# Dense attention kernel: the negative maxima copied by ScalarE and split by GpSimd, the sums over values in halves, the first weight products at another place

## The diff under test

- The transposed negative maxima of a group are copied out of PSUM by ACT into a new tile `nm_f` at the start of step 3 (`take_negmax`), which frees the bank; POOL then makes the three parts from `nm_f` (`split_negmax`), between its splits of queries and keys. DVE does nothing for them any more.
- `sum_values` handles half of the 512 query columns at a time. The eight pieces stand in steps 0, 1, 2, 3 (two), 4, 5 and 6, and none in step 7. ACT copies the sums out after step 6 instead of step 5.
- The four chunks of `first_values` move from ahead of the loop into steps 6 and 7 of group 1 of the first sequence, through ACT's two banks, and ACT copies them.

```diff
@@ -109,6 +109,7 @@
         negmax = sb("negmax", [128, H, NT])
+        nm_f = sb("nm_f", [4 * NT, 128])
         nm_rest = sb("nm_rest", [4 * NT, 128])
@@ -141,7 +142,7 @@
         s_stack = [sem(f"a_stacked{g}") for g in range(H // 4)]
-        s_nmp = sem("a_negmax_split")
+        s_nmf, s_nmc, s_nmp = sem("a_negmax_taken"), sem("a_negmax_chain"), sem("a_negmax_split")
         s_nscr = sem("a_negmax_in_dram")
@@ -155,8 +156,8 @@
         ND, NA, NM = 7 + H * NT + 1, 2 + 4 * H + 2, 2 * G
-        CH = 2 + 2 * G + G + 1
-        A_SCORED = B * (2 + 4 * H) + 2 * (B - 1)
+        CH = 2 + G + 1
+        A_SCORED = B * (2 + 4 * H) + 2 * (B - 1) + 4
         A_LOWER = A_SCORED - 4 * H // 2
@@ -191,7 +192,7 @@
-        values_at = (1, 2, 4, 5)
+        values_at = ((0,), (1,), (2,), (3, 4), (5,), (6,), (7,), ())
@@ -285,16 +286,38 @@
+            def split_negmax(b, g):
+                pool.wait_ge(s_nmf, G * b + g + 1)
+                if not (isinstance(b, int) and (b, g) == (0, 0)):
+                    pool.wait_ge(s_nscr, 16 * (G * b + g))
+                done = 3 * (G * b + g)
+                pool.sem_inc(s_waited, 1)
+                nc.gpsimd.tensor_copy(nm_part[:, 0, :], nm_f[:]).then_inc(s_nmc, 1)
+                pool.wait_ge(s_nmc, done + 1)
+                nc.gpsimd.tensor_tensor(nm_rest[:], nm_f[:], nm_part[:, 0, :], ALU.subtract).then_inc(s_nmc, 1)
+                pool.wait_ge(s_nmc, done + 2)
+                pool.sem_inc(s_waited, 1)
+                nc.gpsimd.tensor_copy(nm_part[:, 1, :], nm_rest[:]).then_inc(s_nmc, 1)
+                pool.wait_ge(s_nmc, done + 3)
+                nc.gpsimd.tensor_tensor(nm_part[:, 2, :], nm_rest[:], nm_part[:, 1, :], ALU.subtract).then_inc(s_nmp, 1)
+
             def body(b, old, cur, new):
+                if old:
+                    split_negmax(b - 1, G - 1)
                 if new:
                     split(pool, nc.gpsimd, b + 1, 0)
+                if cur:
+                    split_negmax(b, 0)
+                if new:
                     split(pool, nc.gpsimd, b + 1, 1)
                 if cur:
+                    split_negmax(b, 1)
                     pool.wait_ge(s_vnext, b + 1)
...
                     nc.gpsimd.tensor_copy(V[:, :, :, 0:HD], v_next[:]).then_inc(s_v, 1)
+                    split_negmax(b, 2)
                 if isinstance(b, int) and b == B:
@@ -377,18 +400,19 @@
-            def sum_values(b, g, t, written):
-
-                if t == 0:
+            def sum_values(b, g, t, half, written):
+
+                if t == 0 and half == 0:
                     if g == 0:
...
                     pe.sem_inc(s_scored, 1)
+                q = slice(S // 2 * half, S // 2 * half + S // 2)
                 for h in range(4):
-                    last = nc.tensor.matmul(ps_pv[32 * h:32 * h + 32, :], V[:, t, 4 * g + h, :], P[:, g % 2, h, t, :],
-                                            start=t == 0, stop=t == NT - 1, skip_group_check=True)
-                if t == NT - 1:
+                    last = nc.tensor.matmul(ps_pv[32 * h:32 * h + 32, q], V[:, t, 4 * g + h, :], P[:, g % 2, h, t, q],
+                                            start=t == 0 and half == 0, stop=t == NT - 1, skip_group_check=True)
+                if t == NT - 1 and half == 1:
                     last.then_inc(pv_full, 1)
@@ -440,8 +464,6 @@
                     project_q_or_k(k, n, copied)
-            for chunk in range(4):
-                local.first_values(chunk, bank_d()).then_inc(d_full, 1)
             pe.wait_ge(s_const, 4)
@@ -467,8 +489,12 @@
                             local.project_qk(g, j // 2)
-                        if j in values_at and values:
-                            sum_values(bv, gv, values_at.index(j), exps_written)
+                        if values:
+                            for piece in values_at[j]:
+                                sum_values(bv, gv, piece // 2, piece % 2, exps_written)
+                        if isinstance(b, int) and b == 0 and (g, j) in ((1, 6), (1, 7)):
+                            for chunk in (2 * j - 12, 2 * j - 11):
+                                local.first_values(chunk, bank_a()).then_inc(a_full, 1)
                         if new and old:
@@ -505,7 +531,7 @@
         def scalar(act, local):
-            ua = Uses(NA)
+            ua, um = Uses(NA), Uses(NM)
             act.sem_inc(a_free, 2)
@@ -516,6 +542,15 @@
                 nc.scalar.copy(xT[:], full()[:]).then_inc(a_free, 1)
+
+            def take_negmax(b, g):
+                n, _ = um.next()
+                act.wait_ge(m_full, n + 1)
+                if not (isinstance(b, int) and (b, g) == (0, 0)):
+                    act.wait_ge(s_nmp, G * b + g)
+                nc.scalar.copy(nm_f[:], ps_m[0:4 * NT, 0:128]).then_inc(m_free, 1)
+                act.wait_ge(m_free, n + 2)
+                act.sem_inc(s_nmf, 1)
@@ -529,18 +564,28 @@
                     there = (old, cur)
-                    exps, values = there[g >= 2], there[g >= 3]
-                    (_, ge), (bv, gv) = group(b, g, 2), group(b, g, 3)
+                    exps, values, taken = there[g >= 2], there[g >= 3], there[g >= 1]
+                    (_, ge), (bv, gv), (bm, gm) = group(b, g, 2), group(b, g, 3), group(b, g, 1)
                     for j in range(8):
                         i, u = j // 2, j % 2
+                        if j == 3 and taken:
+                            take_negmax(bm, gm)
+                        if j == 7 and values:
+                            um.next()
                         if exps:
...
                             local.first_guess(0)
-                        if j == values_at[-1] and values:
+                        if values_at[j] and values_at[j][-1] == 7 and values:
                             act.wait_ge(pv_full, G * bv + gv + 1)
                             nc.scalar.copy(pv_sb[:], ps_pv[:]).then_inc(pv_free, 1)
+                        if isinstance(b, int) and b == 0 and (g, j) in ((1, 6), (1, 7)):
+                            for chunk in (2 * j - 12, 2 * j - 11):
+                                local.first_values(chunk, full()).then_inc(a_free, 1)
+                            if j == 7:
+                                act.wait_ge(a_free, ua.now() + 2)
+                                local.first_values_taken()
                         if new and old:
@@ -562,7 +607,7 @@
-            turns(act, body, [ua])
+            turns(act, body, [ua, um])
@@ -617,17 +662,6 @@
-            def split_negmax(b, g):
-
-                ps = full_m()
-                if not (isinstance(b, int) and (b, g) == (0, 0)):
-                    dve.wait_ge(s_nscr, 16 * (G * b + g))
-                then(nc.vector.tensor_copy(nm_part[:, 0, :], ps[0:4 * NT, 0:128]))
-                nc.vector.tensor_tensor(nm_rest[:], ps[0:4 * NT, 0:128], nm_part[:, 0, :], ALU.subtract).then_inc(m_free, 1)
-                dve.wait_ge(m_free, um.now() + 1)
-                then(nc.vector.tensor_copy(nm_part[:, 1, :], nm_rest[:]))
-                nc.vector.tensor_tensor(nm_part[:, 2, :], nm_rest[:], nm_part[:, 1, :], ALU.subtract).then_inc(s_nmp, 1)
-
             def divide(g):
@@ -667,16 +701,12 @@
                     rotate(1, k, n)
-            for chunk in range(4):
-                local.first_values(chunk, full()).then_inc(d_free, 1)
-            dve.wait_ge(d_free, ud.now() + DB)
-            local.first_values_taken()
...
                     split, values = there[g >= 1], there[g >= 3]
-                    (bm, gm), (_, gv) = group(b, g, 1), group(b, g, 3)
+                    _, gv = group(b, g, 3)
                     for j in range(8):
@@ -698,7 +728,7 @@
                         if j == 2 and split:
-                            split_negmax(bm, gm)
+                            um.next()
                         if new and old:
@@ -1392,6 +1422,12 @@
                 return ps_g[n % NG]
+
+            def first_values(chunk, ps):
+                return nc.scalar.copy(M[0][:, 4 * chunk:4 * chunk + 4, :], ps[:].rearrange("p (h n) -> p h n", h=4))
+
+            def first_values_taken():
+                act.sem_inc(m0_taken, 1)
@@ -1539,6 +1575,7 @@
             part.squares, part.first_guess, part.slot = squares, first_guess, slot
+            part.first_values, part.first_values_taken = first_values, first_values_taken
             dense.scalar(act, part)
@@ -1550,12 +1587,6 @@
                     nc.vector.tensor_copy(mask[:, k], mask_f[:, k:k + 1, :].broadcast_to([128, 8, 2 * W])).then_inc(s_initv, 1)
-
-            def first_values(chunk, ps):
-                return nc.vector.tensor_copy(M[0][:, 4 * chunk:4 * chunk + 4, :], ps[:].rearrange("p (h n) -> p h n", h=4))
-
-            def first_values_taken():
-                dve.sem_inc(m0_taken, 1)
@@ -1721,7 +1752,7 @@
             part = Kept()
-            part.constants, part.first_values, part.first_values_taken = constants, first_values, first_values_taken
+            part.constants = constants
```

## The program it belongs to

```python
# b = 4, s = 512, d_model = 128, 16 heads of 8
query = heads(ct_q @ Wu_q_w + Wu_q_b) + heads(_rope(ct_q @ Wq_r_w + Wq_r_b, cos, sin))
key = heads(ct_kv @ Wu_k_w + Wu_k_b) + heads(_rope(x @ Wk_r_w + Wk_r_b, cos, sin))
value = heads(ct_kv @ Wu_v_w + Wu_v_b)
attn = jnp.einsum('bhqd,bhkd->bhqk', query, key) / scale
attn = jax.nn.softmax(attn, axis=-1)
out = jnp.einsum('bhqk,bhkd->bhqd', attn, value)
x = layernorm(x + out @ Wo_w + Wo_b)
...
# then DEPTH = 6 times
x = attn_layer(shift_tokens(x), Wqkv[i], q_scale[i], k_scale[i], Wo[i]) + x
x = ffn_layer(shift_tokens(x), ln_g[i], ln_b[i], W1[i], b1[i], W2[i], b2[i]) + x
```

## Baseline

| | |
|---|---|
| time, median of 3 runs | 1829.92 us (1823.69 to 1832.15) |
| the profiled execution: its own time | 1833.0 us |
| its span in the profile | 1831.2 us |
| mean granted clock of PE | 0.975 |
| PE, DVE, ACT, POOL busy | 1736.3, 1684.0, 1334.8, 1212.4 us |
| chain that ended last | PE 62%, DVE 21%, ACT 6%, issue 5%, POOL 3%, DMA 1% |

### One profiled run, no edit

One profiled execution on the slowest core, in us unless ns is written; L12 is line 12 of the kernel. 1 busy time (PEld: TensorE's weight loads), 2 busy tenths in 40 slices (PEclk: granted clock), 3 DMA queues, 4 the chain that ended last, 5 costly groups with the idle time before them and its releaser, 6 DMA issues.

```text
span 1831.2 us, 49096 instructions
## 1 busy us (share of the span) xinstructions
PE 1736.3 (95%) x19999; PEld 1009.7 (55%) x20000; DVE 1684.0 (92%) x1540; ACT 1334.8 (73%) x2554; POOL 1212.4 (66%) x894
## 2 busy tenths in 40 slices
PE   7999997779999999999999999999999999999997
PEld 3233332446666656666666566666666666666665
DVE  6787886999999999999999999999999999999974
ACT  0465674767788778877887788778877887888753
POOL 3011114969698777877777877769877788777741
PEclk8699999899999999999999999999999999999999
DMA  5121211000011001110011010101100110001000
GB/s 167 53 62 46 63 39 37 7 11 16 13 48 42 17 9 33 48 42 9 18 28 47 13 43 16 28 12 49 42 16 9 32 48 16 9 18 28 14 13 24
DMA packets 61559, 58.87 MB, mean 32 GB/s; under 512 B 12912, under 2 KB 52016, under 8 KB 61344
## 3 DMA queue, kind: packets, MB, share of 16 engines
q1 hardware_dynamic: 61344, 55.83, 10.6%
HBM read 32.80 MB, written 4.39 MB: 20 GB/s over the span
## 4 chain that ended last, share of the span: by engine, by line
PE 62%; DVE 21%; ACT 6%; issue 5%; POOL 3%; DMA 1%; SPq 0%; DVEq 0%; POOLq 0%; ACTq 0%
PE ps_o L1237 11%; PE ps_g L1181 10%; PE ps_g L1225 9%; PE ps_s L1212 6%; PE ps_g L1190 4%; DVE rot L1623 4%; DVE ss L1601 4%; PE ps_g L1269 3%; PE ps_s L372 3%; PE ps_f L1283 3%; PE ps_o L389 3%; PE ps_g L367 3%; DVE ss_max L1575 2%; DVE PT L1591 2%; DVE den L1583 2%
## 5 line engine op out<-in xcount | busy, mean ns | idle before, releaser
L1058 POOL TENSOR_TENSOR rsin<-qk,scaled_tab 128x1024 f32<-128x1024 f32 x192 | 457.7, 2406 | 18.0 <-PE ps_s L372 13.5
L1181 PE MATMUL ps_g<-wqk,xs 128*128 128x512 f32 x768 | 405.0, 610 | 18.5 <-ACT qk L1405 11.0
L1237 PE MATMUL ps_o<-zT,M 128*128 128x256 f32 x1504 | 342.6, 381 | 0.0
L1452 ACT COPY zT<-ps_g 128x512 f32<-128x512 f32 x384 | 196.4, 597 | 182.2 <-PE ps_g L1225 182.2
L1237 PEld LDWEIGHTS ps_o<-zT,M 128*128 128x128 f32 x1504 | 284.8, 191 | 69.2 <-issue 33.5
L1190 PEld LDWEIGHTS ps_g<-ident,rot 128*128 128x128 f32 x1536 | 190.9, 142 | 215.6 <-issue 148.8
L1082 POOL TENSOR_TENSOR Pl<-Pl,rden_l 128x1024 f32<-128x1024 f32 x96 | 184.5, 1922 | 163.3 <-DVE rcos L1616 140.8
L1405 ACT COPY qk<-ps_g 128x512 f32<-128x512 f32 x376 | 225.3, 599 | 69.8 <-PE ps_g L1181 59.3
L1190 PE MATMUL ps_g<-ident,rot 128*128 128x128 f32 x1536 | 231.5, 274 | 10.7 <-ACT xnT L1476 10.0
L1616 DVE TENSOR_TENSOR rcos<-rcos,rsin 128x2048 f32<-128x2048 f32 x96 | 221.7, 2310 | 12.0 <-POOL rsin L1058 2.2
L1609 DVE TENSOR_TENSOR rcos<-qk,scaled_tab 128x2048 f32<-128x2048 f32 x96 | 223.8, 2331 | 9.7
(11 more groups left out here) (165 smaller groups left out, 2754.3 us busy)
## 6 DMA issues: line engine op xcount, KB each, us to landing
wqk<-in_wqk SPq DMA_DIRECT2D x24, 256.0 KB, 4.0
xs<-xF SPq DMA_DIRECT2D x168, 32.0 KB, 1.9
Q<-q_parts SPq DMA_DIRECT2D x48, 96.0 KB
K<-k_parts SPq DMA_DIRECT2D x48, 96.0 KB
xw<-xw SPq DMA_DIRECT2D x96, 48.0 KB, 1.9
wvT<-in_wvT SPq DMA_DIRECT2D x6, 512.0 KB, 3.9
wo<-in_wo SPq DMA_DIRECT2D x6, 512.0 KB, 4.5
scaled_tab<-in_tab SPq DMA_DIRECT2D x24, 128.0 KB
```

The source lines that it names most:

```text
L1058: nc.gpsimd.tensor_tensor(r4[:, :, :, e, :], n4[:, :, :, 1 - e, :], sin[:, :, :, e, :].broadcast_to([128, 2, H, DH // 2]), ALU.mult).then_ ...
L1181: nc.tensor.matmul(bank_g("qk", T, j)[:], xs[:, it % 2, W + 128 * t:W + 128 * t + 128], wqk[:, S * j:S * j + S], start=True, stop=True).th ...
L1237: last = nc.tensor.matmul(ps_o[:, 0:256], M[(it // B) % 2][:, h, :], zT[:, h, 256 * half:256 * half + 256], start=h == 0, stop=h == H - 1)
L1452: nc.scalar.copy(zT[:, :, q0:q0 + W], full_g("z", T, w)[:].rearrange("p (h q) -> p h q", h=H)).then_inc(g_free, 1)
```

## Forecast, written ahead of the run

PE and DVE were taken to bind in turn in the dense stage. Terms of -4.2, +2.3, -2.5 and +3.3 us sum to -1.1, put at -3 with slack from DVE's relief: 1827 us, range 1815 to 1838.

## Timing with the edit

New time over old: 1.0081, so slower.

The changed kernel takes 1842.24 us (median of 6, 1832.83 to 1852.36) against 1829.16 us (median of 6, 1823.69 to 1832.15): the ratio is 1.0081, with a 95% interval of 1.0057 to 1.0104. It is slower by 0.8%, about 15 us. The longest had the lowest mean clock and the shortest the highest (0.965 at 1852.36 us, 0.976 at 1832.83 us). The profiled execution of the changed kernel is the slowest of its six, so a single profile is compared stretch by stretch, not by its total.

The account below looks back on a forecast made before the run.

Parts of the forecast that it names:

- Six groups were to be 0.7 us shorter each: Six groups with neither projections nor a sequence's end behind them: -0.7 us each, -4.2 us together.
- the steps without a sum: Dense stage, steps without a sum over values: held by DVE, whose two reduces take near 1.3 us.
- A half sum was estimated at 0.57 us: Sums over values: half takes 0.57 us against 1.0 to 1.06 whole, so PE works 0.5 us more a group.
- the prediction had 1.45: Dense stage with spread sums: seven of eight steps need about 1.45 us of PE, above what DVE needs.
- The 0.2 us more in groups with projections: Four groups with query or key projections, where PE is the limit already: +0.2 us each.
- The 0.5 us more in each of the last three groups: Last three groups, beside the first local projections: +0.5 us each; with the four projection groups +2.3 us.
- The start was to give 2.5 us: Start and first groups: DVE is freed of copies and splits, -2.5 us.
- The store was to come 1.1 us later: Three sequence ends: the parts' store comes about 1.1 us later, the next key stack behind it; +3.3 us together.
- The strongest way to the other side: All 16 groups: exponentials wait for rows from POOL's late split, 1 us each, lower clock, 1843 us; slower had chance 0.20.

## Afterwards

### Why the prediction was wrong

The prediction said 1827 us, a small gain, with a range of 1815 to 1838 us. It measured 1842.24 us, 0.81% slower than before. The main cause is two costs of similar size, one from each of two parts of the change. The weight products, moved into the first sequence, stand in PE's way at 1.2 GHz: alone they make the kernel 0.40% slower by the ratio of all times (medians 1834.48 against 1827.71 us). The split of the maxima on ScalarE and GpSimd makes a store late that stands ahead of the next sequence's key stack in SyncE's order: alone it is 0.32% slower (medians 1834.24 against 1829.20 us). Together that is 0.72 of the 0.81%. The third part, the halved sums, costs 0.04% alone, which is within the noise.

The same prices come out when a part is added to others. The weight products cost 0.41% beside the halved sums (0.45 against 0.04%), 0.38% beside the split (0.70 against 0.32%) and 0.37% beside both with SyncE's transfers in the other order (0.38 against 0.01%). One comparison does not fit: halved sums and split without the moved weight products took 0.87%, as much as all three parts.

**Six groups were to be 0.7 us shorter each, as DVE held the steps without a sum.** This is the step that failed first: 4.2 us of gain were counted, and about none came. A steady group took 12.70 us before and takes 12.69 us now, and it took 12.7 us in every kernel that was run, with the small DVE operations or without, with whole sums or halves (one execution had a stretch at the lower clock there). Over the whole group PE is the fuller engine:

```profile
239.85:252.56 12.71, 12.61 (x74) 3.72 (x77) 11.26 (x24) 9.18 (x18) 0.00 (x0) 1.00 0.18 52
```

Of one steady group's 12.71 us in the kernel before, PE is busy for 12.61 and DVE for 11.26. With the split taken off it, DVE is busy for 10.40 us of such a group, and the group still takes 12.70 us. Four banks lie between the engines, so DVE can fall behind in a step without a sum and catch up during a sum, when PE sends it nothing. I compared the two engines step by step (1.3 us of DVE against 0.9 of PE), where the whole group has to be compared. In a step without a sum, from 241.23 to 242.31 us, DVE is indeed busy all the time, but the step takes 1.1 us and not 1.3. The other side of the sum was too small. A half sum was estimated at 0.57 us and measures 0.58 us from its start to the next matmul, but the whole step lasts 1.55 us, where the prediction had 1.45:

```profile
261.70 0.64 PE L413 MATMUL ps_o<-P,V 128*32 128x256 f32 x8
...
262.27 0.39 PE L390 MATMUL ps_g<-K,Q 72*128 72x512 bf16 x1
...
263.25 0.64 PE L413 MATMUL ps_o<-P,V 128*32 128x256 f32 x8
```

(here 262.27 - 261.70, and 263.25 - 261.70). Nor do seven of the eight steps hold one half each, as the prediction counted: step 3 holds two, and lasts 1.97 us (258.18 to 260.15) as a step with a whole sum did. Eight half sums take 0.6 us more than four whole sums of 1.00 us, and since the group did not grow, the evened steps give back about as much. The 0.2 us more in groups with projections came out as 0.3 us (15.5 to 15.8 us). The 0.5 us more in each of the last three groups can't be judged: the last distance between transposes varies from 16.1 to 19.3 us between the kernels.

**The start was to give 2.5 us, since DVE is freed of copies and splits.** DVE is freed: with the split alone the second group is 1.1 us shorter, 11.3 instead of 12.4 us. But the prediction counted only what DVE loses and left out what PE gets. Ahead of the loop the products ran beside DVE's work, ahead of a wait of 0.81 us for the first key stack. Taking them away from there brought the first transpose only 0.4 us forward (44.5 against 44.9 us). In their new place there is nothing to hide behind: two blocks of 3.78 us at 1.2 GHz, and DVE waits 2.56 and 3.39 us behind them. With the weight products alone moved, the distance from the first to the second transpose is 19.5 instead of 12.4 us: 7.1 us for a term that the prediction put at nothing. In the changed kernel this distance is 18.4 us, so here the start lost 6.0 us instead of winning 2.5.

**The store was to come 1.1 us later and the key stack with it, at three sequence ends, for 3.3 us.** The mechanism was right at the second and third end and the delay too, 1.26 us. Its price was too small there. With the split alone PE's wait for the keys grows from 1.49 to 2.65 us at the second end and from 0.22 to 1.78 us at the third, and the groups behind them grow by 2.1 and 2.9 us (19.9 to 22.0, 16.1 to 19.0). At the first end the wait did not grow (1.57 after 2.03 us); the 1.4 us more there go with a clock that rises 4 us later. So two ends cost 5.0 us, where the sum had 3.3 us for three. The sum also left out the granted clock. The kernel before already falls to 1.2 GHz for some 7 us behind each of its waits of 2.03 and 1.49 us. In the changed kernel PE waits 3.19 us for the keys at the second end and is granted 1.2 GHz behind the wait:

```profile
165.00:182.00 17.00, 13.81 (x58) 5.09 (x57) 7.42 (x15) 5.11 (x10) 0.61 (x1) 0.62 0.24 72
```

With SyncE's transfers in the other order, key stack ahead of the store, that group takes 17.5 instead of 24.0 us, the clock is 1.00 all through it, and the whole changed kernel takes 1832.68 us, 0.38% over the kernel before instead of 0.81%. With the split given back to DVE and the order left alone it takes 1834.06 us, 0.45% over. The other order also takes away waits that the kernel before has itself, and that kernel was not run with it, so its gain is not the split's cost alone. The Trainium skill, page "TensorE: Matmul & The Clock Gate", section "HAM oscillation — how this bites in real kernels", warns of kernels whose matmuls wait for transfers again and again, since the clock falls back in the waits. The trace agrees: 3.19 us of wait, and behind it a matmul of 0.61 us where the same one lasted 0.39 us before the change.

**The strongest way to the other side, every group's exponentials waiting for their rows (1843 us), met the time but not the mechanism.** The steady groups did not grow at all; the late store hurt at the ends of the sequences, through the transfers behind it. That its 1843 us lie close to the measured time is luck.

**What stays open.** In the profiled executions the clock came back at 72 us before and at 111 us after, which makes the distance from the third to the fourth transpose 26.6 instead of 19.7 us. It goes with the halved sums: of six profiled kernels with halved sums five rise at about 100 us or later, of the five with whole sums all rise by about 85 us. But each was profiled once. Three of the five are the slowest execution of their kernel, about 20 us above its fastest, and the sixth, which rises at 79 us, is the fifth fastest of twelve. The halved sums alone took 1824 to 1828 us in eight executions and 1835 to 1844 us in four, and the ratio shows no cost (1.0004). What makes one execution rise early and another late is not known. Halves and split together cost 0.87%, more than the sum of both, and with the turned order 0.01%: so this excess went away with the late key stack. Why putting back the weight products alone brought nothing (1843.05 us), although the second group became 7.1 us shorter, is not shown beyond the wide spread of that kernel (1832 to 1854 us). Nor is it known what would keep the clock up in the first sequence. From the last of the sixteen transposes to the end the changed kernel is 4.2 us shorter (1850.5 - 301.6 against 1831.2 - 278.1 us). It is 1548.7 to 1551.4 us in all ten other profiled kernels and 1553.1 us in the kernel before, so this is rather a long stretch of that one execution than a gain of the change; it was not followed up.

### What to carry to other kernels

Between two engines with several buffers, compare their work over a whole period of the schedule: the engine that falls behind in one step may catch up in the next, and then relieving it gives nothing. When work is moved, write down for every engine what it gets, and at which granted clock it will run there, not only what the relieved engine loses. A small operation on a slower engine costs by what is queued behind its result; if a large transfer that is needed sooner stands behind it in one queue, turn the order. When parts of a change are judged by putting them back, add them singly too: here one part cost 0.40% alone, and putting it back into the whole changed kernel brought nothing.

### What was unexpected of the hardware

A PE that the profile shows as busy did not bring the clock back. In the changed kernel PE is busy for 38.00 of 38.00 us from 72 to 110 us, granted 0.50, that is 1.2 GHz; before that it had been at 1.2 GHz since about 34 us, busy for 37.92 of 38.00 us. The kernel before rose at 72 us with a smaller busy share, 36.25 of 38.00 us. The Trainium skill, page "TensorE: Matmul & The Clock Gate", section "What's actually happening", says that activity releases the lower clock. Busy time as the profile counts it did not do so here, and the measurement decides.

At 1.2 GHz a half sum takes 1.01 us to the next matmul (73.51 to 74.52 us in the changed kernel) and 0.58 us at 2.4 GHz. So the eight halves of a group cost about 3.4 us more at the lower clock. A whole sum takes 1.87 us there (88.91 to 90.78 us in the kernel before) and 1.00 us at 2.4 GHz, so four of them cost about 3.5 us more: halving does not make the lower clock dearer.

Short waits went together with long stretches at 1.2 GHz. In the kernel before a wait of 2.03 us stands ahead of 6.9 us at 0.50, and a wait of 1.49 us ahead of about as much; in the changed kernel one of 3.19 us goes with 14 us. Behind waits of 0.22 to 0.93 us at sequence ends the clock did not fall.
